# A two-pass fp16 matmul kernel: an accumulation moved ahead of unpacking, rescaling folded into the differences, first products in another order

**Profile.** One profiled execution on the slowest core, in us unless ns is written; L12 is line 12 of the kernel. 1 busy time (PEld: TensorE's weight loads), 2 busy tenths in 40 slices (PEclk: granted clock), 3 DMA queues, 4 the chain that ended last, 5 costly groups with the idle time before them and its releaser, 6 DMA issues.

```text
span 967.4 us, 12594 instructions
## 1 busy us (share of the span) xinstructions
PE 955.2 (99%) x4516; PEld 445.6 (46%) x4516; DVE 738.0 (76%) x948; ACT 379.8 (39%) x546; POOL 420.3 (43%) x369
## 2 busy tenths in 40 slices
PE   7998999999999999999999999999999999999998
PEld 7743444444444444444444444444444444444443
DVE  4978787777868778686877768687776868778546
ACT  2583453343434333333443333443333343433321
POOL 5568583442616344261534527144351724536000
PEclk9999999999999999999999999999999999999999
DMA  8401101110100111011011101101110010100013
GB/s 223 77 12 21 15 13 17 19 12 12 24 12 13 13 23 13 12 19 16 13 12 22 15 13 16 21 13 12 18 19 12 13 24 13 12 1 0 1 44 131
DMA packets 143360, 23.92 MB, mean 25 GB/s; under 512 B 138626, under 2 KB 138626, under 8 KB 143298
## 3 DMA queue, kind: packets, MB, share of 16 engines
q1 hardware_dynamic: 142290, 22.60, 13.4%
q0 software_dynamic: 384, 0.39, 0.2%
q10 hardware_dynamic: 624, 0.12, 0.1%
HBM read 18.89 MB, written 4.19 MB: 24 GB/s over the span
## 4 chain that ended last, share of the span: by engine, by line
PE 94%; ACT 2%; DVE 2%; issue 1%; DMA 0%; SPq 0%; DVEq 0%
PE bank L1078 30%; PE bank L1080 30%; PE bank L1079 30%; PE bank L1062 3%; DVE shifted L733 0%; ACT hidden L520 0%; ACT split L584 0%; DVE acc L873 0%; ACT hidden L525 0%; DMA split<-L_cond_weights 0%; ACT hidden L513 0%; DVE h_full L837 0%; DVE h_full L833 0%; ACT w_down L556 0%; DMA who_first<-itok_B 0%
## 5 line engine op out<-in xcount | busy, mean ns | idle before, releaser
L1078 PE MATMUL bank<-hidden,w_hi 128*128 128x512 f16 x888 | 337.6, 380 | 0.0
L1079 PE MATMUL bank<-hidden,w_hi 128*128 128x512 f16 x888 | 337.6, 380 | 0.0
L1080 PE MATMUL bank<-hidden,w_lo 128*128 128x512 f16 x888 | 337.6, 380 | 0.0
L873 DVE SCALAR_TENSOR_TENSOR acc<-bank,down_unit,acc 128x512 f32<-128x512 f32 x256 | 189.6, 741 | 83.7 <-PE bank L1080 82.4
L1078 PE MATMUL bank<-w_down,split 128*128 128x512 f16 x512 | 194.5, 380 | 2.8 <-DVE acc L873 2.8
L1080 PE MATMUL bank<-w_down,split 128*128 128x512 f16 x512 | 194.6, 380 | 0.0
L1079 PE MATMUL bank<-w_down,split 128*128 128x512 f16 x512 | 194.5, 380 | 0.0
L575 ACT ACTIVATE part<-part,gate_unit 128x512 f32<-128x512 f32 x90 | 64.8, 720 | 243.8 <-DVE part L850 243.8
L1078 PEld LDWEIGHTS bank<-hidden,w_hi 128*128 128x128 f16 x888 | 86.9, 98 | 111.1 <-ACT part L563 9.4
L850 DVE TENSOR_TENSOR part<-bank,part 128x1024 f32<-128x1024 f32 x90 | 109.2, 1213 | 34.9 <-PE bank L1080 33.4
L1080 PEld LDWEIGHTS bank<-hidden,w_lo 128*128 128x128 f16 x888 | 87.0, 98 | 105.3 <-issue 0.8
(11 more groups left out here) (95 smaller groups left out, 815.6 us busy)
## 6 DMA issues: line engine op xcount, KB each, us to landing
acc<-x SPq DMA_DIRECT2D x8, 512.0 KB, 5.7
packed<-L_ffn_gate_W_packed SPq DMA_DIRECT2D x64, 64.0 KB
packed<-L_ffn_up_W_packed SPq DMA_DIRECT2D x64, 64.0 KB, 2.0
packed<-L_ffn_down_W_packed SPq DMA_DIRECT2D x64, 64.0 KB, 2.3
out<-acc SPq DMA_DIRECT2D x16, 256.0 KB, 2.0
scales<-L_ffn_gate_scales SPq DMA_DIRECT2D x64, 4.0 KB
scales<-L_ffn_up_scales SPq DMA_DIRECT2D x64, 4.0 KB, 2.0
scales<-L_ffn_down_scales SPq DMA_DIRECT2D x64, 4.0 KB, 2.2
```

The source lines that it names most:

```text
L873: nc.vector.scalar_tensor_tensor(tile, down_bank(k), down_unit[:, u % 2:u % 2 + 1], tile, ALU.mult, ALU.add).then_inc(acc_done, 1)
L1078: nc.tensor.matmul(ps, a_hi, b_hi, start=(opens and n == 0), stop=False, skip_group_check=True)
L1079: nc.tensor.matmul(ps, a_hi, b_lo, start=False, stop=False, skip_group_check=True)
L1080: made = nc.tensor.matmul(ps, a_lo, b_hi_for_lo, start=False, stop=(n == len(terms) - 1), skip_group_check=True)
```

**Old kernel.**

- median of 3 runs: 969.85 us (968.99 to 970.65)
- the profiled execution: 969.21 us, span 967.4 us
- TensorE (PE) busy: 955.2 us, 99%
- VectorE (DVE) busy: 738.0 us, 76%
- ScalarE (ACT) busy: 379.8 us, 39%
- GpSimd (POOL) busy: 420.3 us, 43%
- the chain that ended last: PE 94%, ACT 2%, DVE 2%, issue 1%

**Reference program.**

```python
h    = einsum('bct,bcd->bdt', x, cond_w[itok])          # x (32, 64, 512), cond_w (200, 64, 64)
xt   = h.reshape(2048, 512)
W*   = LUT[codes] * scales                               # gate, up (4096, 512); down (512, 4096)
gate = xt @ Wg.T ;  up = xt @ Wu.T
out  = x + (gelu_tanh(gate) * up) @ Wd.T                 # all float32
```

**Modification.** Seven edits. In VectorE's list the accumulation `add_down(0, 5)` goes ahead of the transposition and unpacking of the next weights, and `add_down(0, 6)` ahead of T1. ScalarE no longer rescales the left blocks of h (B11, B21) in place; the differences multiply them by the factor, or by its negative, as they read them. The order in which the first eight tiles of h are made becomes 4, 5, 6, 7, 0, 1, 2, 3, and the loads of x for tiles 6 and 7 and for tiles 0 and 1 change places. VectorE finds h's largest value and its units ahead of the unpacking of up's weights, and makes the low halves of h ahead of up's scaling. The broadcast of that largest value goes into the middle of a tile on PE. In ScalarE's list two copies of h go ahead of up's first high part.

```diff
-H_ORDER = (4, 5, 0, 1, 6, 7, 2, 3)
+H_ORDER = (4, 5, 6, 7, 0, 1, 2, 3)
...
+        h_negative = sb("h_negative", [P, 2], F32)
...
             for b in (8, 10):
                 load_mix(sp, nc.sync, b)
-            load_x(nc.sync, 0)
+            load_x(nc.sync, 3)
             load_scales(GATE)
             load_scales(UP)
             load_scales(DOWN)
-            load_x(nc.sync, 3)
+            load_x(nc.sync, 0)
             load_x(nc.sync, 1)
...
             def rescale(j, which):
-                if which in (B11, B21):
-                    act.wait_ge(h_early_lo_done[j], 1 if which == B11 else 2)
...
             hidden_hi(0, B21)
-            weights_hi(0, UP, 1)
             keep_half(1, 1, 0)
             keep_half(1, 1, 1)
+            weights_hi(0, UP, 1)
             weights_hi(0, UP, 2)
...
-            rescale(0, B11)
             down_hi(0, 0)
             down_hi(0, 1)
             gelu(0, C21)
             inter_hi(0, C11)
-            rescale(0, B21)
...
             gelu(1, C11)
-            rescale(1, B11)
             weights_hi(1, GATE, 3)
             hidden_hi(0, T3)
-            rescale(1, B21)
             gelu(1, C21)
...
+                nc.vector.tensor_scalar(h_negative[:, one], h_factor[:, one], -1.0, None, ALU.mult).then_inc(h_negative_done, 1)
...
-                    dve.wait_ge(h_scaled_done[j], 3)
+                    dve.wait_ge(h_scaled_done[j], 2)
+                    dve.wait_ge(h_early_lo_done[j], 2)
+                    dve.wait_ge(h_negative_done, j + 1)
                     dve.wait_ge(h_lo_done[0], 6 if j else LATE[B22] + 1)
-                    nc.vector.tensor_tensor(t1, b12, b11, ALU.subtract).then_inc(t_done[j], 1)
+                    nc.vector.scalar_tensor_tensor(t1, b11, h_negative[:, one], b12, ALU.mult, ALU.add).then_inc(t_done[j], 1)
...
-                    nc.vector.tensor_tensor(t3, t2, b11, ALU.subtract).then_inc(t_done[j], 1)
+                    nc.vector.scalar_tensor_tensor(t3, b11, h_negative[:, one], t2, ALU.mult, ALU.add).then_inc(t_done[j], 1)
...
-                    dve.wait_ge(h_scaled_done[j], 4)
-                    nc.vector.tensor_tensor(t4, b21, t2, ALU.subtract).then_inc(t_done[j], 1)
+                    nc.vector.scalar_tensor_tensor(t4, b21, h_factor[:, one], t2, ALU.mult, ALU.subtract).then_inc(t_done[j], 1)
...
             largest_h(0, 2)
-            scale(0, GATE, 1)
             largest_h(0, 3)
             most_h(0)
+            scale(0, GATE, 1)
             turn(0, GATE, 1)
+            h_across(0)
             shift(0, UP, 0)
-            h_across(0)
             shift(0, UP, 1)
+            h_units(0)
             mask(0, UP)
             scale_units(0, UP)
-            scale(0, UP, 0)
-            h_units(0)
-            turn(0, UP, 0)
             hidden_lo(0, B11)
             hidden_lo(0, B21)
+            scale(0, UP, 0)
+            turn(0, UP, 0)
...
             inter_lo(1, C21)
+            add_down(0, 5)
             turn(1, UP, 1)
             shift(1, DOWN, 0)
             shift(1, DOWN, 1)
             mask(1, DOWN)
             scale_units(1, DOWN)
-            add_down(0, 5)
+            add_down(0, 6)
             difference_of(1, T1)
-            add_down(0, 6)
             inter(1, C12)
...
                 for kc in range(KC):
+                    if j == 1 and n == 1 and i == 0 and kc == 2:
+                        spread(h_largest[:, 0:1], 1, h_largest_done, 1, h_top_done)
...
             second_tile(1, 0)
-            spread(h_largest[:, 0:1], 1, h_largest_done, 1, h_top_done)
             second_tile(1, 1)
```

More of the change, by code:

```diff
@@ L209, in build @@
         h_factor_done = sem("h_factor_done")
+        h_negative_done = sem("h_negative_done")
         h_square_done = sem("h_square_done")
@@ L820, in difference_of @@
             def difference_of(j, which):
+                one = slice(j, j + 1)
                 b11, b12, b21, b22 = (raw_of(j, b) for b in (B11, B12, B21, B22))
```

**Predicted.** TensorE, 99% busy, was taken to bound the kernel. The terms -4.5 + 3.0 + 3.3 = +1.8 us, taken as +1.3 us for loads landing sooner, gave 971.2 us, range 966.5 to 974.0.

**After the run.** The kernel needs nearly the same time, 0.43% more.

The changed kernel takes 973.9 us (median of 5 runs, 973.23 to 974.6), the kernel before 969.85 us; the ratio is 1.0043 with a 95% interval of 1.0028 to 1.0058. The change makes the kernel slower by about 4 us. The forecast was 971.2 us with a range up to 974.0. A ratio is taken over all runs of both kernels and can differ by some 0.0005 from the quotient of the two medians.

What follows compares the result with a forecast made beforehand.

Steps and rivals of the forecast that it cites:

- a net gain of 1.5 us: Around the up product: of 4.5 us from the removed accumulation wait, some 3 us come back and 1.5 us stay gained.
- The wait for the accumulation goes: TensorE at 93.37 us: the 2.84 us wait for VectorE's accumulation and 1.7 us of slow matmuls vanish, about 4.5 us.
- TensorE waits at the start: Tile 7 is wanted at 12.0 us, its last mixing load lands at 15.3 us: TensorE waits about 3.3 us.
- Nothing behind gives it back: After the start: TensorE is busy throughout, so no later stretch recovers the 3.3 us.
- A new wait at the up product for unit 1's last gating multiplication: Up product at 104.13 us: TensorE waits again, 4.5 - 1.4 - 0.5 = 2.6 us; some 3 us come back.
- 1.4 us of slack: Up product at 104.13 us needs the gating multiplication that ends at 102.7 us, a slack of 1.4 us.
- a slow stretch behind it: Matmuls behind the new wait at the up product perhaps run slowly; wait and stretch were put at some 3 us.
- that credit: Before unit 1's last gating multiplication: the rescaling dropped on ScalarE gives back perhaps 1.2 us.
- Taking 0.5 us off the sum: Whole kernel: the summed +1.8 us was lowered to +1.3 us, allowing for loads that land sooner.

**Why the prediction fell short of the loss.**

The main cause of the loss is the order of the first tiles. TensorE now wants tiles 6 and 7 before their mixing matrices have landed: it waits 1.77 us ahead of one and 1.86 us ahead of the other. With only the tile order and the two loads of x changed, the kernel took 973.31 us against 969.97, 3.3 of the 4.05 us. With everything changed but these it took 970.68 us. The forecast had this loss at 3.3 us, but set a net gain of 1.5 us from the removed wait against it. That gain did not come, since the removed wait returned elsewhere at full size.

- **The wait for the accumulation goes: right.** The forecast removed 2.84 us of waiting and 1.7 us at the low clock. The changed kernel does the accumulation at 91.93 us, and TensorE runs on past the place.
- **TensorE waits at the start: right, and nearly in size.** The forecast was 3.3 us, from a load issued near 9.2 us that lands 6.1 us later. It was issued at 9.25 and landed 6.54 us later. There were two waits, for tile 6 too, and they sum to 3.63 us.
- **Nothing behind gives it back: right but for 0.5 us.** With the new start alone, the old wait of 2.8 us kept its length. Only the first fp16 matmuls gave back some, since fewer of them ran 0.43 us apart.
- **A new wait at the up product for unit 1's last gating multiplication: right in place and cause, wrong in size.** This is the step that failed. The forecast: TensorE comes 4.5 us earlier to a product with 1.4 us of slack, the accumulation put ahead costs 0.7 us more and the lighter ScalarE gives back 1.2, so 2.6 us, "perhaps with a slow stretch behind it", some 3 us in all, and 1.5 us of the removed wait stay as a gain. Measured, it is 3.07 us of waiting, a gap of 3.2 us between matmuls, with 1.7 us more in a stretch at a granted clock of 0.58, and 0.5 us ahead of it for a low weight half from GpSimd: 5.4 us against the 4.7 us that were removed (a gap of 3.0 us between matmuls and its 1.7 us). Two things were missed in it. The slow stretch was counted at 0.4 us, though the wait in the profile before, of nearly the same length, had one of 1.7 us. And 1.2 us were credited to the rescaling taken off ScalarE; with the accumulations moved alone the wait is 3.1 us, and with all edits but the start it is 3.1 us too, so that credit was nothing. Without it the forecast's own terms give 4.5 - 1.4 + 0.7 = 3.8 us, and the two gaps measure 3.7.
- **Why the credit was nothing.** The four rescalings left ScalarE, but what counts is VectorE and GpSimd. The chain of waits into the multiplication runs through GpSimd's sums, low halves and scaling, 93.76 to 103.2 us, and ScalarE doesn't appear in it. From the transposition that starts it to the one that ends it, it takes 10.63 us with the rescalings on ScalarE and 10.64 us without.
- **Taking 0.5 us off the sum.** The terms added up to +1.8 us, and the forecast took +1.3 us "for loads that land sooner". The last one landed later, 6.54 us after its issue instead of 6.1, so the 0.5 us had no ground. Of the 3.0 us between the forecast's +1.3 and the +4.3 of the profiles, the new wait with its stretch makes 2.4, this allowance 0.5, and the start and the removed wait the rest.

Why the multiplication was late is shown too. With the accumulations moved and VectorE's transpositions of the down weights, with ScalarE's rounding of them, put behind it, the 3.1 us wait disappears and the kernel takes 967.98 us, faster than before by 2.0 us (ratio 0.998, 0.997 to 0.9989). VectorE had stood in order at a transposition whose input GpSimd had not made, with the urgent multiplication behind it. The 2.0 us are less than half of the 4.7 us removed: a gap of 0.7 us ahead of the low weight half stays, and 1.8 us of waiting, a gap of 2.0 us between matmuls, come back at the next copy by ScalarE, which hangs on the same transpositions. How much of the rest could be had by thinning GpSimd's chain was not tried. Nor was it tried to have tile 7's load land sooner.

The seven edits make three groups by their worth: the start costs 3.3 us; the accumulation removes 4.7 us and gets 5.4 us of new delay; the other edits show no effect that these runs tell from zero.

**What to carry to other kernels.**

When a wait of a busy engine is taken out, list what that engine reads in the next few microseconds and when each is made: the slack of the next product, 1.4 us here, bounds what the removal can be worth as long as the work behind it stays where it is. An instruction put ahead in an in-order list delays all that it passes, here by 0.7 us, and uses up part of that slack. Price the slow stretch with the wait, by the row of a wait of like length. Before tiles are reordered, set the time at which each is wanted beside the time at which its load lands, the last small load on a queue above all.

**What the runs showed of the hardware.**

A load of 16 KB took 6.54 us to land when it was issued at 9.25 us among loads of x and scales of 256 to 512 KB each, while the same load on SyncE's queue, issued between 3.2 and 5.1 us with one load of x ahead of it, took 2.0 us (median of two). The Trainium skill, "DMA: Bandwidth & Descriptors", section "Anatomy of one DMA — SWDGE (gpsimd) path", has for that path a fixed cost of some 2 us plus the bytes at the full rate. The early loads agree with that in size, though they went by another path; the late one took three times as much, and here the measurement decides. Which part of it was spent where was not measured.

The waits of TensorE differed in what came behind them. Behind the one of 3.07 us the granted clock fell to 0.58, with the matmuls 0.43 us apart, the 1.2 GHz level; behind a wait of 1.84 us it stayed at 1.00, with 0.216 us, the 2.4 GHz level. All five traces with a wait of 2.84 or 3.07 us between fp16 matmuls show the slow stretch; the shorter wait stands in one trace. The Trainium skill's "TensorE: Matmul & The Clock Gate", section "HAM oscillation — how this bites in real kernels", says that a long wait can make the matmuls behind it start slow; these rows agree.

VectorE's low-part instruction took three times as long where GpSimd's work on h ran beside it as where GpSimd was idle. Timeline of the changed kernel, the same instruction twice and GpSimd's pair around the second:

```profile
57.71 0.69 DVE L867 SCALAR_TENSOR_TENSOR split<-split,first 128x512 f16<-128x512 f16 x1
...
89.79 2.21 DVE L867 SCALAR_TENSOR_TENSOR split<-split,first 128x512 f16<-128x512 f16 x1
...
86.25 5.20 POOL L443 TENSOR_TENSOR hidden<-h_full,hidden 128x1024 f16<-128x1024 f32 x2
```

The second ends at 92.0 us, 0.55 us after GpSimd's pair at 91.45; beside the first GpSimd ran nothing. The Trainium skill's "SBUF — State Buffer", section "SBUF: two separate sides", says that VectorE and GpSimd share a pair of ports which one of them holds for a whole instruction; the ends of these rows agree with that.

With the old tile order, TensorE waited 0.8 to 1.0 us for the gather of tile 1 in three of the runs' traces and not at all in the profile before. With the new start alone the span is 4.0 us longer than in that profile, while the medians differ by 3.3 us; this is a likely reason for the difference, but no run separates it.
